# A two-layer post-norm transformer kernel: causal squares moved into filled operand rows, v copied by ScalarE, side work moved between units

## The diff under test

Two rows per half that were zeros (q side) and ones (k side) now hold the causal mask of the 64x64 squares that are masked as a whole: the product of the two sides is -3.0e38 there and 0 elsewhere. They are made at the start, copied by VectorE with the zeros and ones into all four operand buffers, and cleared on the q side by DMA ahead of the first four jobs of layer 1. The first of the two mask matmuls then spans 64 instead of 128 columns per head. v is copied out of its bank by ScalarE in two instructions instead of by VectorE in four; its bias is folded once, at slot 4, into the output bias (`bv @ wo + bo1`). In layer 1 the scores of v go from unit 5 to 7, the second half of q and k from unit 4 to 5, the transposes of the attention output, of the expert input, the gate and the rank by one unit, so that they stand behind odd units. VectorE's remainder of q and k goes from unit 0 to 2 in layer 1, ScalarE's second part of it from unit 1 to 3 and GpSimd's third from 2 to 4 in both layers; in layer 0 the scores of v go from unit 3 to 4.

```diff
+MASK_AT = 6 * HD
-V_TURN = (5, 3)
+V_TURN = (7, 4)
+V_COPY = ((1, 0), (0, 5))
+QK_AT = ((3, 5), (3, 4))
+PROJECT = (7, 5)
+REST_AT = (2, 0)
-LATE_O = (6, 4)
+LATE_O = (5, 4)
...
+            def load_block_masks():
+                hold(sp, consts_ready, MASK_STEPS)
+                hold(sp, empty_ready, 2)
+                for hf in range(2):
+                    at = hf * ROWS_G + MASK_AT
+                    sp.dma_start(empty_ops[at:at + 2], block_mask[:, 0:2]).then_inc(mask_in, 16)
+            def clear_block_masks(r):
+                for hf in range(2):
+                    at = hf * ROWS_G + MASK_AT
+                    sp.dma_start(q_ops[at:at + 2, r], block_mask[:, 2].unsqueeze(1).to_broadcast([2, HH, S])).then_inc(mask_off[r], 16)
...
                 else:
                     lo = a - nh
-                    cols = bank[:].rearrange("p (a s) -> p a s", a=nh)[:, :, nk - P + lo * ROWS_G:nk]
-                    mask = causal_g[at:at + ROWS_G, 0:P - lo * ROWS_G].unsqueeze(1).to_broadcast([ROWS_G, nh, P - lo * ROWS_G])
+                    to = nk - P + lo * ROWS_G
+                    cols = bank[:].rearrange("p (a s) -> p a s", a=nh)[:, :, to:to + ROWS_G]
+                    mask = causal_g[at:at + ROWS_G, 0:ROWS_G].unsqueeze(1).to_broadcast([ROWS_G, nh, ROWS_G])
...
-                    if u == V_TURN[n < B] and hf == 0 and is_job(n + 1):
-                        score_v(i, par, n)
...
-                    if u == 4 and hf == 0 and is_job(n - 2) and layer_of(n - 2) == 1:
+                    if u == 3 and hf == 0 and is_job(n - 2) and layer_of(n - 2) == 1:
                         turn_hn(i, par, n)
...
-                    if u in (3, 4) and hf == 1 and is_job(n + 4):
-                        score_qk(i, par, n, u - 3)
-                    if u == 6 and hf == 0 and is_job(n - 2) and layer_of(n - 2) == 1:
+                    if u == V_TURN[n < B] and hf == 0 and is_job(n + 1):
+                        score_v(i, par, n)
+                    for t in range(2):
+                        if u == QK_AT[n < B][t] and hf == 1 and is_job(n + 4):
+                            score_qk(i, par, n, t)
+                    if u == 5 and hf == 0 and is_job(n - 2) and layer_of(n - 2) == 1:
                         gate(i, par, n)
-                    if u == 0 and hf == 0 and is_job(n - 3) and layer_of(n - 3) == 1:
+                    if u == 1 and hf == 0 and is_job(n - 3) and layer_of(n - 3) == 1:
                         rank(i, par, n)
...
                 if n == 4:
+                    pe.wait_ge(bv_spread, 1)
+                    pe.wait_ge(m_rows_ready, 2 * n + 2)
+                    nc.tensor.matmul(ps_mv[:, 0:D], bv_rep[:], w_out[:, 1], start=True, stop=True,
+                                     skip_group_check=True).then_inc(bv_projected, 1)
+                    pe.wait_ge(bias_folded, 1)
...
+            def copy_v(i, par, n):
+                k, p = n + 1, (par + 1) % 2
+                job = 2 * i + par + 1
+                act.wait_ge(v_scored, job + 1)
...
+                for blk in range(BLK):
+                    head = v_aug[:, p, blk].rearrange("p (w a) c -> p w (a c)", a=2)
+                    dst = bass.AP(head.tensor, head.offset, [head.ap[0], [64, HH], [48, 2], [1, HD]])
+                    ins = nc.scalar.activation(dst, ps_mv[:, blk * P:(blk + 1) * P].rearrange("p (w a d) -> p w a d", w=HH, a=2),
+                                               ACT.Copy)
+                ins.then_inc(v_ready, 1)
...
+                    if u == 3 and hf == 0 and is_job(n + 3):
+                        second_qk(*at_slot(n - 1))
...
-                        if hf == 0 and is_job(n + 3):
-                            second_qk(*at_slot(n - 1))
...
+            def fill_ops(r):
+                nc.vector.tensor_copy(qk_ops[:, r].bitcast(F32), empty_ops[:].bitcast(F32).unsqueeze(2).to_broadcast([P, 2, HH, S // 2])
+                                      ).then_inc(zeros_ready, 1)
...
-                        if u == 0 and is_job(n + 3):
+                        if u == REST_AT[n < B] and is_job(n + 3):
                             rest_qk(*at_slot(n - 1))
...
-                        if u == V_TURN[n < B] + 1 and is_job(n + 1):
-                            copy_v(i, par, n)
-                        if u == 7 and routed:
+                        if u == 6 and routed:
                             route(i, par, n, 0)
...
-                    if u == 2 and hf == 0 and is_job(n + 3):
+                    if u == 4 and hf == 0 and is_job(n + 3):
                         third_qk(i, par, n)
```

More of the change, by code:

```diff
@@ L136, in seq_postln_kernel @@
         below_b = sb("below_b", [P, P], BF16)
+        block_mask = sb("block_mask", [2, 3, S], BF16)
+        empty_ops = sb("empty_ops", [P, 2, S], BF16)
         ones_b = sb("ones_b", [P, P + ROWS_G], BF16)
@@ L145, in seq_postln_kernel @@
         ln2 = sb("ln2", [P, 2])
-        bv_all = sb("bv_all", [P, D])
+        bv_col = sb("bv_col", [P, 1])
+        bv_rep = sb("bv_rep", [P, P])
         bo_all = sb("bo_all", [P, 2, D])
@@ L240, in seq_postln_kernel @@
         ops_in = [sem(f"ops_in{r}") for r in range(4)]
+        mask_in = sem("mask_in")
+        mask_off = [sem(f"mask_off{r}") for r in range(4)]
         m_in = [sem(f"m_in{r}") for r in range(4)]
@@ L249, in seq_postln_kernel @@
         zeros_ready = sem("zeros_ready")
-        ones_ready = sem("ones_ready")
+        empty_ready = sem("empty_ready")
         b1_turned = sem("b1_turned")
@@ L271, in seq_postln_kernel @@
         v_ready = sem("v_ready")
+        bv_spread = sem("bv_spread")
+        bv_projected = sem("bv_projected")
+        bias_folded = sem("bias_folded")
         acc_copied = sem("acc_copied")
@@ L321, in seq_postln_kernel @@
         N_CONSTS = 4 + 2 + 2 + 2 + 2 + 2
-        MASK_STEPS = 9
-        CONST_STEPS = 20
+        MASK_STEPS = 16
+        CONST_STEPS = 27
         IDENT_STEPS = 3
@@ L383, in load_ops @@
                 else:
-                    hold(sp, zeros_ready, (2, 4, 7, 8)[k])
-                    if k >= 2:
-                        hold(sp, ones_ready, k - 1)
+                    hold(sp, zeros_ready, (1, 2, 5, 6)[k])
                 heads = slice(hf * HH, (hf + 1) * HH)
@@ L437, in load_other_consts @@
                 sp.dma_start(bo_all[:, 1], bo1.partition_broadcast(P)).then_inc(consts_in, 16)
-                sp.dma_start(bv_all[:], bv.partition_broadcast(P)).then_inc(consts_in, 16)
+                sp.dma_start(bv_col[:], bv.unsqueeze(1)).then_inc(consts_in, 16)
                 for t, v in enumerate((ln2_g, ln2_b)):
@@ L442, in load_other_consts @@
                 sp.dma_start(gate_b_all[:], gate_b.partition_broadcast(P)).then_inc(consts_in, 16)
+            load_block_masks()
             def slot(i, par, n):
@@ L449, in slot @@
                     load_ops(i, par, n, 2, 1)
+                    if B <= n + 2 < B + AHEAD:
+                        clear_block_masks((n + 2) % AHEAD)
                 if n == -1:
@@ L487, in max_wait @@
                     pe.wait_ge(ops_in[2 * p + of], 16 * LOAD_DMAS * (i + (par + d) // 2 + 1))
+                    if B <= k < B + AHEAD:
+                        pe.wait_ge(mask_off[k % AHEAD], 16 * 2)
                 if not (k == 0 and of == 0 and u < 2):
@@ L731, in step @@
                         turn_oo(i, par, n)
-                    if u == LATE_O[n <= B] + 1 and hf == 0 and is_job(n - 1):
+                    if u == PROJECT[n <= B] and hf == 0 and is_job(n - 1):
                         project(i, par, n)
-                    if u in (3, 4) and hf == 1 and is_job(n + 4):
-                        score_qk(i, par, n, u - 3)
-                    if u == 6 and hf == 0 and is_job(n - 2) and layer_of(n - 2) == 1:
+                    if u == V_TURN[n < B] and hf == 0 and is_job(n + 1):
[4 more added lines that the diff above has]
+                    if u == 5 and hf == 0 and is_job(n - 2) and layer_of(n - 2) == 1:
                         gate(i, par, n)
-                    if u == 0 and hf == 0 and is_job(n - 3) and layer_of(n - 3) == 1:
+                    if u == 1 and hf == 0 and is_job(n - 3) and layer_of(n - 3) == 1:
                         rank(i, par, n)
@@ L868, in second_qk @@
                 nc.scalar.activation(parts[:, p, 1:5:3], rest[:], ACT.Copy).then_inc(qk_second, 1)
+            def copy_v(i, par, n):
+                k, p = n + 1, (par + 1) % 2
+                job = 2 * i + par + 1
+                act.wait_ge(v_scored, job + 1)
+                if k == 0:
+                    act.wait_ge(zeros_ready, 6)
+                if k >= 2:
+                    act.wait_ge(pv_done, 2 * (job - 1))
+                for blk in range(BLK):
[4 more added lines that the diff above has]
+                ins.then_inc(v_ready, 1)
             def copy_acc(i, par, n, d, hf):
@@ L913, in step @@
                         copy_ooT(i, par, n)
-                    if u == 5 and hf == 0 and is_job(n - 2) and layer_of(n - 2) == 1:
```

(47 more changed lines are left out.)

## The computation

```python
# layer 0, x: (16, 256, 128)
scores = einsum('bhqd,bhkd->bhqk', q, k) / sqrt(8)
scores = where(triu(ones, k=1), -inf, scores)
x = layernorm(x + softmax(scores) @ v @ Wo + bo)
# layer 1
hn = layernorm(x) * ln1_g + ln1_b
q, k, v = hn @ wq + bq, hn @ wk + bk, hn @ wv + bv
x1 = x + softmax(q @ k.T / sqrt(8)) @ v @ wo + bo1
hn2 = layernorm(x1) * ln2_g + ln2_b
e = argmax(hn2 @ gate_w + gate_b)
x = layernorm(x + x1 + relu(hn2 @ w1[e] + b1[e]) @ w2[e] + b2[e])
```

## The kernel as it stood

| | before |
|---|---|
| median of 3 runs | 620.92 us (620.42 to 622.72) |
| the profiled execution's own time | 621.01 us |
| its span in the profile | 618.9 us, 18840 instructions |
| TensorE matmul busy | 554.4 us (90%) |
| VectorE busy | 469.9 us (76%) |
| ScalarE busy | 420.4 us (68%) |
| GpSimd busy | 404.0 us (65%) |
| mean granted TensorE clock | 0.973 |

### One profiled run, no edit

One profiled execution on the slowest core, in us unless ns is written; L12 is line 12 of the kernel. 1 busy time (PEld: TensorE's weight loads), 2 busy tenths in 40 slices (PEclk: granted clock), 3 DMA queues, 4 the chain that ended last, 5 costly groups with the idle time before them and its releaser, 6 DMA issues.

```text
span 618.9 us, 18840 instructions
## 1 busy us (share of the span) xinstructions
PE 554.4 (90%) x6051; PEld 331.4 (54%) x6052; DVE 469.9 (76%) x1352; ACT 420.4 (68%) x974; POOL 404.0 (65%) x894
## 2 busy tenths in 40 slices
PE   6899999999999999888999999999988962999992
PEld 3455555555555555434444444444444531999991
DVE  5577777877787779978888888888888344587772
ACT  2146666766666677667888888888877740878881
POOL 4256877777777888735566666666655562577773
PEclk9999999999999999989999999999999985999996
DMA  4878786556545565535455555555541104333220
GB/s 120 134 155 182 186 209 131 122 111 136 115 108 107 123 121 122 112 78 112 99 120 112 117 120 117 111 120 112 112 106 32 53 21 157 84 89 99 83 66 9
DMA packets 76642, 68.42 MB, mean 111 GB/s; under 512 B 10980, under 2 KB 67719, under 8 KB 76560
## 3 DMA queue, kind: packets, MB, share of 16 engines
q1 hardware_dynamic: 67632, 55.73, 42.4%
q10 hardware_dynamic: 6144, 5.27, 3.2%
q0 software_dynamic: 2784, 6.37, 2.9%
HBM read 44.26 MB, written 22.74 MB: 108 GB/s over the span
## 4 chain that ended last, share of the span: by engine, by line
PE 72%; DVE 9%; issue 5%; DMA 5%; ACT 5%; SPq 1%; POOL 1%; DVEq 0%; POOLq 0%
PE ps_max L504 16%; PE ps_acc L575 15%; PE ps_x L625 5%; PE ps_max L511 5%; DVE negmax L990 5%; PE ps_max L782 4%; PE ps_acc L794 4%; PE ps_mv L596 3%; PE ps_acc L649 3%; PE ps_acc L635 2%; PE ps_exp L542 2%; DMA qk_ops<-parts_dram 2%; ACT probs L820 2%; DVE rest L1003 2%; PE ps_exp L782 2%
## 5 line engine op out<-in xcount | busy, mean ns | idle before, releaser
L990 DVE TENSOR_REDUCE negmax<-ps_max 128x2 f32<-128x512 f32 (+1 forms) x448 | 300.1, 681 | 85.0 <-PE ps_max L511 53.3
L820 ACT ACTIVATE probs<-ps_exp 128x512 f32<-128x512 f32 x448 | 256.0, 595 | 96.0 <-PE ps_exp L542 90.1
L504 PE MATMUL ps_max<-qk_ops 61*128 61x256 bf16 (+1 forms) x1024 | 167.1, 259 | 22.1 <-DVE negmax L990 17.1
L542 PE MATMUL ps_exp<-qk_ops 64*128 64x256 bf16 (+1 forms) x1024 | 162.6, 260 | 0.9 <-ACT probs L820 0.6
L575 PE MATMUL ps_acc<-probs,v_aug 128*32 128x256 f32 (+1 forms) x2048 | 124.6, 360 | 0.2 <-ACT probs L820 0.2
L504 PEld LDWEIGHTS ps_max<-qk_ops 61*128 61x128 bf16 x1024 | 59.5, 94 | 106.2 <-issue 52.2
L1322 POOL TENSOR_SCALAR_AFFINE_SELECT probs<-probs 128x256 f32<-128x256 f32 (+1 forms) x192 | 89.8, 482 | 34.7 <-ACT probs L820 33.5
L575 PEld LDWEIGHTS ps_acc<-probs,v_aug 128*32 128x32 f32 x2048 | 53.4, 109 | 51.3 <-issue 20.5
L511 PE MATMUL ps_max<-causal_g,shifted_b 64*128 64x256 bf16 (+2 forms) x384 | 72.9, 269 | 0.0
L542 PEld LDWEIGHTS ps_exp<-qk_ops 64*128 64x128 bf16 x1024 | 60.1, 94 | 5.5 <-ACT probs L820 4.0
L1525 POOL DMA_INDIRECT out_dram<-zout,tokens x39 | 39.4, 1009 | 19.4 <-issue 10.1
(11 more groups left out here) (142 smaller groups left out, 922.6 us busy)
## 6 DMA issues: line engine op xcount, KB each, us to landing
parts_dram<-parts SPq DMA_DIRECT2D x32, 384.0 KB, 4.0
qk_ops<-parts_dram SPq DMA_DIRECT2D x64, 192.0 KB
qk_ops<-parts_dram SPq DMA_DIRECT2D x64, 128.0 KB
trow<-rows_dram SPq DMA_DIRECT2D x39, 130.0 KB, 2.1
qk_ops<-parts_dram SPq DMA_DIRECT2D x64, 64.0 KB
x_dram<-yn SPq DMA_DIRECT2D x16, 131.0 KB, 4.9
xin<-x_dram SPq DMA_DIRECT2D x16, 131.0 KB, 2.3
xin<-in_L_attn_x_dram SPq DMA_DIRECT2D x16, 128.0 KB, 2.7
```

What stands on the lines that cost most here:

```text
L504: last = nc.tensor.matmul(bank[:, a * nk:(a + 1) * nk], q_ops[at:at + MAX_ROWS, r, h, blk * P:(blk + 1) * P], k_ops[at:at + MAX_ROWS, r, h ...
L542: last = nc.tensor.matmul(bank[:, w * nq:(w + 1) * nq], k_ops[at:end, r, h, kb * P:(kb + 1) * P], q_ops[at:end, r, h, q0:S], start=(w == 0 ...
L820: nc.scalar.activation(probs[:, hf, u], ps_exp[u % 2][:], ACT.Exp, scale=SCALE).then_inc(exp_done, 1)
L990: nc.vector.tensor_reduce(dst, src, AX.X, ALU.max, negate=True).then_inc(max_reduced, 1)
```

## On the chip

| | before | after |
|---|---|---|
| median | 621.82 us (620.42 to 623.23) | 632.88 us (632.19 to 635.81) |
| the profiled execution's own time | 621.01 us | 635.81 us |
| its span | 618.9 us | 634.0 us |
| TensorE matmul busy | 554.4 us | 539.9 us |
| VectorE busy | 469.9 us | 458.6 us |

What follows compares the result with a forecast made beforehand. The prediction took TensorE to bound both attention layers. Gains of 10 + 4 + 7 less 1.5, about 20 us, gave 601 us, with a range of 591 to 612.

Steps and rivals of the forecast that it cites:

- The term of 10 us for the narrower mask: Layer 0, TensorE: a third of the mask's columns goes, from about 31 us of chain, a gain of about 10 us.
- The term of 4 us for TensorE's wait ahead of the scores of v: Layer 0: v's scores come one unit later, so the wait on ScalarE shrinks; 4 of 9.5 us idle gained.
- The term of 7 us in layer 1: Layer 1: VectorE's remainder moves behind unit 2 and its copies of v go; 7 of TensorE's 14.4 us idle gained.
- The charge of 1.5 us: Slot 4's bias fold, where TensorE waits for VectorE, and operand-filling copies at the start: a loss of 1 to 2 us together.
- The way to a slower time that was named: ScalarE's copies of v delay exponentials by 0.8 us in each of 32 slots: about 626 us; chance of slower 0.06.
- The premise that TensorE bounds both layers: TensorE's matmuls busy 220.5 of 230 us in layer 0, 195.6 of 210 in layer 1; other engines at 59 to 84%.

## Review

### Why the prediction was wrong

The forecast was 601 us from four terms, and the measured 632.88 us lies 11 us above the kernel before (621.82) instead of 20 below. Below, a slot goes from one residual add of VectorE to the next; it consists of units, in each of which TensorE fills banks of scores, VectorE reduces one to maxima and ScalarE takes the exponential of another.

The main cause of the measured outcome is one move in layer 1 that the prediction put at nothing, without a reason: the second half of q and k's scores behind unit 5 instead of unit 4. It takes ScalarE's first part of them (the first of the three bf16 terms, 0.84 us on ScalarE) from before the exponential of unit 5 to behind it. In its old place the scores are done before ScalarE asks for them, and while it makes the part TensorE works on the probabilities times v (1.00 us in its chain). In the new one TensorE does that work first, ScalarE stands idle for 1.00 us until the scores end, and only after the part comes the next exponential; behind units 6 and 7 no side work is left for TensorE, so it waits up to 1.0 us per slot. This move made alone on the kernel before took the time from 621.47 to 630.22 us and the layer 1 slot from 15.21 to 15.97; undone alone in the changed kernel, it took the time from 632.88 to 627.77 and the slot from 16.14 to 15.38.

The terms one by one:

- The term of 10 us for the narrower mask, a third of the mask's columns: its size per slot was right. Made alone, the mask took the steady slot of layer 0 from 13.84 to 13.11 us, and 0.73 us is a little over the 0.6 us that 10 us make in each of 16 slots. What failed is the step from slot to kernel: with the mask alone the kernel took 622.37 us beside 621.47. In its profiled execution eight steady slots won 5.8 us, and 2.9 us went at the start, where TensorE stalled and its granted clock was halved for a while. In the full change the slot is 13.56 us, so 0.45 of the 0.73 us is gone too. The trace shows TensorE there behind VectorE's unbroken row of remainder, normalising, denominators and reductions, with the scores of v no longer ahead of that wait but behind it. Which of layer 0's moves does it was not isolated; the later second and third part of q and k are not it, since with them put back the slot was longer, 13.74 us.
- The term of 4 us for TensorE's wait ahead of the scores of v: that wait did go, but the one for VectorE took its place, and nothing of the term is left in a slot that is longer than with the mask alone.
- The term of 7 us in layer 1, from moving VectorE's remainder of q and k and its copies of v away: it was zero or less. With q and k's scores put back and all other moves kept, the slot was 15.38 us, 0.17 above the kernel before. The prediction saw part of the wait moving to the expert input's transpose, and it was more than a part: in that kernel, from 320 to 460 us, TensorE's matmuls waited 6.6 us for VectorE's reductions instead of 9.9, but 7.7 us at the transpose, 0.86 in a slot, where they hadn't waited before.
- The charge of 1.5 us for the fold of v's bias into the output bias and for the start: the fold was sized rightly, since its slot is 2.4 us over a steady one after and 0.8 before, and the first residual add came 2.3 us earlier. What was missed is that the next job's residual comes by a load that doesn't come earlier: it was there at 61.0 us after and at 60.3 before. GpSimd waited 4.15 us for it instead of 1.16, TensorE stood still for 1.39 and 1.47 us behind GpSimd's masking, and the granted clock fell to 0.50; that slot took 19.7 us instead of 13.8. In the kernel with the expert input's transpose one unit later, whose order is the same there, TensorE stood still for 1.44 and 1.48 us, the clock stayed at 1.00 and the slot took 16.6 us, so about 3 us of it belong to the clock. With ScalarE's second and GpSimd's third part put back in layer 0 the load came no earlier (60.9 us), and the kernel took 633.09 us.
- The way to a slower time that was named, 626 us by ScalarE's copies of v delaying exponentials: the engine was right and the work was not. With layer 1's placement put back and the copies of v kept on ScalarE, the slot was 15.16 us.

The premise that TensorE bounds both layers was read rightly but for one figure: VectorE, ScalarE and GpSimd were at 65 to 84% before, not 59 to 84%. Nothing hangs on it.

What stays open: with all of layer 1's placement put back the steady slots returned, but the kernel took 629.74 us, as two slots in which layer 1 enters were long. One, 18.66 us, belongs to the old placement: it was 17.54 us before and 15.17 in the changed kernel. The other, 17.18 us at a granted clock of 0.84, was 17.10 us at 0.90 in the changed kernel and 15.58 us at 1.00 with q and k's scores alone put back, though the order of work up to there is the same in all three; before, it was 14.50 us. Why the clock falls there in one execution and not in another wasn't found.

### What to carry to other kernels

When side work moves between units, look on the engine that answers it for what it now stands in front of, and on TensorE for what covers it: an activation of 0.84 us was free beside 1.00 us of other matmuls, and one unit later, where it first had to wait 1.00 us for its input, cost 0.76 us a slot. Price each move of a bundle by itself; here the one that was put at nothing cost 8.75 us when made alone. A saving per slot is a saving of the kernel only if the stretches around it, the start above all, don't fall into a wait that also costs the clock; and work that arrives earlier gains nothing where the load that it needs stays where it was.

### What the runs showed of the hardware

TensorE's clock fell after two short stops of the engine, and not every time. In the changed kernel TensorE stood still for 1.39 and 1.47 us between 61 and 65.1 us (its matmuls were busy for 2.21 of the 4 us from 60 us on), and from 64 to 72 us the granted clock was 0.50, the 1.2 GHz level, although they were busy for 6.80 of those 8 us. With the expert input's transpose moved, which leaves the order there as it is, stops of 1.44 and 1.48 us (2.03 of 4 us busy) were followed by a granted clock of 1.00 in every window up to 92 us. With the mask alone, two stops of 1.50 and 1.52 us, in stretches of 4 us with 2.50 and 2.49 us busy, came before a fall to 0.69 and 0.50. The Trainium skill's page "TensorE: Matmul & The Clock Gate" says, in its Part 1, that the halved clock is the default and that recent activity lifts it; the traces agree in direction, and they show that much the same two stops can be followed by the fall or not. The price can be as much as the stall itself: against a steady slot of 13.6 us, the stalled slot took 3.1 us more where the clock stayed up (16.6 us), and 3.1 us more again where it fell (19.7 us).
